# First layer's messages: the rest of the message is written over the message in PSUM

## The diff under test

`left` is no longer a buffer in SBUF but the PSUM tile of the message itself: VectorE's first subtraction reads `msg` and writes its result over it, and ScalarE and the second subtraction read it from there. The wait of `rest_part` for the low part of the group before goes. TensorE's transposes of the next group now wait for `lw`, the end of the low part, where they waited for `hw` and `r1` (the ends of the high part and of the first subtraction).

```diff
-            msg, left = (a.rearrange("p (t d) -> p t d", d=D)
-                         for a in (ps_cnt[:, 0:T * D], work[:, work_at + T * P:work_at + T * P + T * D]))
+            msg = ps_cnt[:, 0:T * D].rearrange("p (t d) -> p t d", d=D)
+            left = msg
...
                     def back(i, j):
-                        e.wait_ge(hw, count_of(i, j, 1))
-                        e.wait_ge(r1, count_of(i, j, 1))
+                        e.wait_ge(lw, count_of(i, j, 1))
                         e.wait_ge(m, count_of(i, j))
...
                     def rest_part(i, j):
-                        e.wait_ge(lw, count_of(i, j, 1))
                         e.wait_ge(hw, count_of(i, j))
                         e.tensor_tensor(left, msg, rows_b[j][:, :, 0:D], ALU.subtract).then_inc(r1, 1)
```

## The program it belongs to

```python
Wxh = x @ Wl.T + bl
h = silu(rbf @ Wf1.T + bf1)
f_ij = h @ Wf2.T + bf2
msg = f_ij * Wxh[j]
agg = segment_sum(msg, i, num_segments=x.shape[0])
```

## Baseline

| What | Value |
|---|---|
| median of 3 runs | 3252.3 us (3244.86 to 3255.75) |
| the profiled execution's own time | 3243.08 us |
| span of its profile | 3241.4 us |
| VectorE busy | 2508.7 us (77%) |
| GpSimd busy | 2242.6 us (69%) |
| TensorE busy (matmuls) | 2025.8 us (62%) |
| ScalarE busy | 1005.4 us (31%) |
| scatters of the first layer start | from 86.0 to 2231.5 us |

### One profiled run, no edit

One profiled execution on the slowest core, in us unless ns is written; L12 is line 12 of the kernel. 1 busy time (PEld: TensorE's weight loads), 2 busy tenths in 40 slices (PEclk: granted clock), 3 DMA queues, 4 the chain that ended last, 5 costly groups with the idle time before them and its releaser, 6 DMA issues. The chain is left out here.

```text
span 3241.4 us, 57000 instructions
## 1 busy us (share of the span) xinstructions
PE 2025.8 (62%) x18002; PEld 1346.5 (42%) x18002; DVE 2508.7 (77%) x4978; ACT 1005.4 (31%) x2287; POOL 2242.6 (69%) x2187
## 2 busy tenths in 40 slices
PE   4655555555555556666676666763783666648886
PEld 3222222222222233334343444443783555547776
DVE  7877777767777777778887788774875999968887
ACT  3222222222222222222222222221676776631001
POOL 2777777777777777777777777774232666658885
PEclk6888888888888788888888888886755877779999
DMA  8544444333333334444444445443653999989997
GB/s 243 164 126 125 126 126 152 96 96 96 96 95 94 91 121 131 126 138 139 141 144 145 136 147 149 148 122 113 199 173 110 384 396 381 384 332 401 393 403 293
DMA packets 237919, 605.83 MB, mean 187 GB/s; under 512 B 86223, under 2 KB 103503, under 8 KB 225079
## 3 DMA queue, kind: packets, MB, share of 16 engines
q1 hardware_dynamic: 163151, 385.88, 37.1%
q0 software_dynamic: 67488, 210.15, 17.5%
q10 hardware_dynamic: 7088, 7.31, 0.9%
HBM read 403.92 MB, written 199.25 MB: 186 GB/s over the span
## 5 line engine op out<-in xcount | busy, mean ns | idle before, releaser
L1420 POOL DMA_INDIRECT region_rows<-x_space,pos x1664 | 1639.4, 985 | 525.9 <-issue 522.2
L1216 PE MATMUL ps_rc<-ident,work 128*128 128x128 f32 x832 | 174.5, 347 | 758.9 <-DVE work L1316 758.9
L1123 ACT CAST x_space<-ps_rc 128x512 bf16<-128x512 f32 x208 | 121.7, 585 | 1451.9 <-PE ps_rc L1216 1451.9
L1216 PEld LDWEIGHTS ps_rc<-ident,work 128*128 128x128 f32 x832 | 113.6, 173 | 930.6 <-issue 930.6
L1305 DVE TENSOR_REDUCE rank<-work 128x8 f32<-128x784 f32 x208 | 323.4, 1555 | 21.4
L1209 PE MATMUL ps_fx<-work,w_wf 128*128 128x512 f32 x416 | 247.5, 678 | 60.2 <-ACT work L1114 58.5
L1321 DVE TENSOR_TENSOR work<-ps_rc,x_space 128x512 f32<-128x512 f32 x208 | 143.8, 692 | 117.8 <-ACT x_space L1123 117.8
L1202 PE MATMUL ps_fx<-work,x_space 128*64 128x512 bf16 x1248 | 225.5, 478 | 0.0
L1179 PE MATMUL ps_th<-x_space,w_wf 128*128 128x512 f32 x416 | 221.1, 615 | 0.0
L1301 DVE TENSOR_TENSOR work<-onehot,ps_rc 128x784 f32<-128x784 bf16 x208 | 202.0, 971 | 7.1
L1285 DVE COPY x_space<-edges_space 128x16 f32 (+1 forms) x208 | 41.1, 198 | 212.8 <-DMA region_rows<-x_space,pos 208.7
(11 more groups left out here) (309 smaller groups left out, 5213.1 us busy)
## 6 DMA issues: line engine op xcount, KB each, us to landing
tmp_space<-key_rows SPq DMA_DIRECT2D x98, 576.0 KB, 12.6
x_space<-rbf SPq DMA_DIRECT2D x104, 512.0 KB, 3.8
tmp_space<-rel_rows SPq DMA_DIRECT2D x104, 512.0 KB
region_rows<-x_space,pos POOLq DMA_INDIRECT x1664
tmp_space<-region_rows SPq DMA_DIRECT2D x48, 441.0 KB, 4.1
tmp_space<-region_rows SPq DMA_DIRECT2D x25, 588.0 KB, 5.0
region_rows<-x_space SPq DMA_DIRECT2D x12, 1176.0 KB, 6.8
tmp_space<-region_rows SPq DMA_DIRECT2D x25, 539.0 KB, 4.6
```

The costliest lines, as they stand in the source:

```text
L1216: last = e.transpose(ps_cnt[:, t * P:(t + 1) * P], product[:, t * P:(t + 1) * P], ident[:, :])
L1420: e.indirect_dma_start(out=region_rows, out_offset=bass.IndirectOffsetOnAxis(ap=pos[j][:, t:t + 1], axis=0), in_=rows_f[j][:, t, :], in_of ...
```

## On the chip

Run time stayed within half a per cent, down by 0.43%.

| Kernel | Median | Runs | Ratio to before, 95% interval |
|---|---|---|---|
| before | 3245.45 us | 10 (3243.53 to 3255.75) | |
| after | 3234.78 us | 10 (3231.23 to 3241.03) | 0.9957 [0.9947, 0.9967] |

The change makes the kernel faster by 0.43%, 14 us by the ratio and 10.7 us by the two medians. The profiled execution of after took 3236.26 us, with a span of 3234.4 us. The first layer's scatters now start from 85.9 to 2221.2 us, which is 2135.3 us, where the kernel before had 2145.5 us. So the gain lies in the stage of the change, on the engine that sets its pace. The spans of the two profiles, 3241.4 and 3234.4 us, differ by only 7.0 us, so what follows this stage took some 3 us longer in the profile of after.

A forecast was written before the change was run, and what follows sets the result against it. GpSimd's scatters were taken to bound the changed stage, with VectorE ahead by 208.7 us of waiting. The change summed to nothing on that path, under 1 us at the last group, giving 3251 us, range 3241 to 3261 us.

The forecast's parts named there:

- GpSimd sets the pace of the stage: First layer's scatter stage: GpSimd's 1664 scatters fill nearly the whole 2145.5 us, 10.4 us for each of 208 groups.
- the forecast's sum for the scatters: GpSimd in the changed stage: 1639.4 us busy and 525.9 us between scatters, 2165.3 us together.
- The new waits of TensorE and VectorE bind nothing: TensorE's transposes already wait for their own group's product; the wait rest_part loses was long done; no new bound.
- The subtractions stay within 30 ns and ScalarE's copy gets faster: VectorE's subtractions (692 and 690 ns) stay within 30 ns; ScalarE's middle copy goes from 618 to 585 ns.
- the path that sets the end: GpSimd's scatter path: net change nothing; VectorE's at most some 0.1 us per group, 20 us over 208, only alters its waiting.
- The forecast way to the other side: VectorE in place on one PSUM bank: 1.5 us more per group instead of 0.1, the kernel taking about 3355 us.

## Afterwards

### Why the prediction was wrong

The prediction was 3251 us, within 0.3% of before, with a range from 3241 to 3261 us; the kernel took 3234.78 us. A part of the distance lies in the base: the forecast started from three runs of before with a median of 3252.3 us, and ten runs have 3245.45 us. But the gain of 0.43% that was measured against those ten lies outside the 0.3% as well, so the forecast of no change missed. The main cause of the measured outcome: VectorE's second subtraction (the low part) read both its inputs from SBUF, and GpSimd's scatters that began while it ran were held until it ended. In the trace of before that lengthened 55 of 1664 scatters by 16.3 us in all, on the engine that sets the pace. With one input in PSUM the excess is gone. With the changed waits and all else in SBUF the kernel took 3250.14 us (ratio to before 1.0003); when the second subtraction alone then read one input from PSUM, it took 3237.51 us (ratio 0.9966). The changed kernel, given an SBUF input there again, lost its gain (3249.59 us, ratio 1.0004).

- GpSimd sets the pace of the stage. Right, though the forecast's sum for the scatters, 1639.4 us busy and 525.9 us idle, is 2165.3 us and so longer than the stage of 2145.5 us: the 525.9 us of idle time hold one wait of 18.8 us that lies ahead of the first scatter. Without it the scatters and the 0.3 us between them are 2146.5 us and fill the stage, and the whole gain came from their busy time; GpSimd's idle time stayed at 526 us.
- The new waits of TensorE and VectorE bind nothing. Right. With the waits changed alone the time was that of before (ratio 1.0003).
- The subtractions stay within 30 ns and ScalarE's copy gets faster. Right: 692 to 700 ns, 690 to 688, 618 to 586.
- The forecast held that the change comes to nothing on the path that sets the end, because VectorE gains or loses at most some 0.1 us for each group and that only alters its 208.7 us of waiting for scatters. This is the step that failed. It charged the operand's place only to the engine that runs the instruction, and took the scatter's mean of 985 ns as fixed. But the median of the scatters was 958 ns and the longest 1602: 1664 x 27 ns, about 45 us on the pacing engine, depended on what VectorE was doing when a scatter began, and 16.3 us of them on this operand. VectorE's operand was on the critical path through GpSimd's durations, and not through a wait.
- The forecast way to the other side, a much slower subtraction in place in PSUM, did not occur: the first subtraction took 8 ns more (700 for 692 ns).

The Trainium skill, page "SBUF — State Buffer", section "Who interferes with whom", says that a VectorE instruction with two SBUF inputs contends with a GpSimd instruction that reads SBUF, and that one with at most one SBUF input, outside the modes that use two ports, does not. The traces agree on the subtraction: 16.3 us of excess with two SBUF inputs, none with one. The same section tells of a probe in which a `tensor_tensor` did not stall a DMA; the indirect DMAs of this kernel were stalled by one, and for them the measurement decides. That it is the scatter's reading of its list of positions in SBUF that is held would fit this, but no run here shows it.

### What to carry to other kernels

Where GpSimd paces a stage with indirect DMAs, compare the median of their durations with the mean: the difference is time that another engine may be causing, and it shows in no wait. Then look at which VectorE instruction was running as the long ones began; one that reads both inputs from SBUF is the suspect. Here one input in PSUM freed the scatter at no cost to the instruction that reads it (690 ns before, 688 after) and 8 ns to the one that writes it. An operand's place has to be costed on both engines, even if the engine that reads it has time to spare.

### What the hardware showed beyond that

- The hold depends on which of the two begins first. In the trace of before, 13 scatters began between 110 ns ahead of the second subtraction's start and 38 ns behind it, and none was held (954 to 961 ns), though it ran through most of their time. The other 55, which began 38 to 527 ns behind its start, were all held, took 1481 to 989 ns, the less the later they began, and ended 0.83 us after it.
- VectorE is held too. Where a scatter of the trace of before began between 4 ns ahead of the second subtraction's start and 38 ns behind it, the subtraction took 718 to 760 ns instead of 677 to 694, in eight of its 208 executions, and ended 0.23 to 0.24 us before the scatter. With one input in PSUM none took over 694 ns.
- Other instructions of VectorE held scatters as well in before: the one-hot comparisons with two SBUF inputs (12.7, 9.8 and 2.3 us of excess) and a bf16 comparison of one SBUF tensor with a scalar for each partition (128 x 1024, 4.2 us). Some 31 us of such excess are left in the kernel after. The float32 reduction of 128 x 784 to 128 x 8 from SBUF was running 0.13 us into 228 scatters, the multiplication with one PSUM input into 191 and the first subtraction, with one PSUM input, into 101; none of these was over the median by more than 26 ns, and only three by more than 8 ns.
- ScalarE's other instructions got a little longer. Its activation L1114 took 677 ns in before and in the two kernels whose rest stays in SBUF, and 690 to 691 ns in the three traces where the rest lies in PSUM; the small copies behind it, which have both ends in SBUF, took 214 to 215 ns in the first three and 226 to 227 ns in the others (128 x 14, bf16). Two things part these kernels, VectorE's write to PSUM and the middle copy's read from it, and no run has one without the other, so the cause stays open. L1114 ran beside no first subtraction in any of these traces, so it is not the two at once. None of this is on the path here.
